# One launch of attention and a mixture of experts: who issues the transfers of w_down in the expert stage

## The edit

The two transfers of w_down of an expert are issued on ScalarE's queue. Those of experts 0 and 1 are issued by ScalarE at the start of the block, after the same wait for the memsets; those of expert e + 2 at the end of ScalarE's body of expert e. SyncE keeps gate and up and the slot table, and has no wait for the memsets any more.

```diff
         load_gu(0, 0)
         load_gu(1, 1)
-        sp.wait_ge(S["pads"], 5)
-        load_dn(0, 0)
-        load_dn(1, 1)
         sp.wait_ge(sem("table_part"), 16 * CHOICES)
...
         with sp.Fori(0, EXPERTS // 2 - 2) as i:
             for k in range(2):
                 load_gu(2 * i + k + 3, 1 - k)
-                load_dn(2 * i + k + 2, k)
         load_gu(EXPERTS - 1, 1)
-        load_dn(EXPERTS - 2, 0)
-        load_dn(EXPERTS - 1, 1)
...
     def _(act):
+        def load_dn(e, k):
+            if not (isinstance(e, int) and e < 2):
+                hold(act, S["dn_low"], e - 1)
+            down = a["w_down"][bass.ds(e, 1)].squeeze(0)
+            act.dma_start(dn_raw[k][:, 0, :], down[0:P, :]).then_inc(dn_in[k], 16)
+            act.dma_start(dn_raw[k][0:TAIL, 1, :], down[P:INNER, :]).then_inc(dn_in[k], 16)
...
             if not first:
                 weighted(e - 1, 1 - k)
-
+            if not (isinstance(e, int) and e + 2 >= EXPERTS):
+                load_dn(e + 2, k)
+
+        act.wait_ge(S["pads"], 5)
+        load_dn(0, 0)
+        load_dn(1, 1)
         high_rows(0, 0)
         every(body)(act)
```

## What the kernel has to compute

```python
g = jnp.einsum('ech,ehi->eci', buf, w_gate)        # 512 -> 176
u = jnp.einsum('ech,ehi->eci', buf, w_up)          # 512 -> 176
y = jnp.einsum('eci,eih->ech', silu(g) * u, w_down)  # 176 -> 512
out = zeros.at[rows].add(y[flat_e, p] * topk_w)
```

## Baseline

| | us |
|---|---|
| median of 3 runs | 3421.13 |
| the profiled execution: its own time | 3430.28 |
| the profiled execution: its span | 3428.5 |

### Profiler output for the unedited kernel

One profiled execution on the slowest core, in us unless ns is written; L12 is line 12 of the kernel. 1 busy time (PEld: TensorE's weight loads), 2 busy tenths in 40 slices (PEclk: granted clock), 3 DMA queues, 4 the chain that ended last, 5 costly groups with the idle time before them and its releaser, 6 DMA issues. The chain is left out here.

```text
span 3428.5 us, 70486 instructions
## 1 busy us (share of the span) xinstructions
PE 3070.2 (90%) x20864; PEld 2673.4 (78%) x20864; DVE 2377.8 (69%) x5266; ACT 1733.7 (51%) x4075; POOL 1811.4 (53%) x3269
## 2 busy tenths in 40 slices
PE   3389999998999998999999889999998858999997
PEld 1279999887888887888888778888887537777786
DVE  2366666767787877677788767777787616777775
ACT  2255665555555554555555455555554224555553
POOL 0053454435556654465555455565552456777775
PEclk8599999999999999999999999999999878999999
DMA  8411010112111111211111121111114348999997
GB/s 285 169 44 41 28 43 28 64 38 87 47 40 40 58 65 38 76 60 43 58 40 40 65 90 41 41 59 41 40 71 157 86 80 218 244 236 239 239 238 160
DMA packets 186355, 323.63 MB, mean 94 GB/s; under 512 B 27361, under 2 KB 105057, under 8 KB 176849
## 3 DMA queue, kind: packets, MB, share of 16 engines
q1 hardware_dynamic: 130096, 227.18, 19.4%
q0 software_dynamic: 41344, 75.72, 12.0%
q10 hardware_dynamic: 14752, 18.88, 1.6%
HBM read 227.28 MB, written 94.51 MB: 94 GB/s over the span
## 5 line engine op out<-in xcount | busy, mean ns | idle before, releaser
L716 POOL TENSOR_TENSOR attnT<-scaled,attnT 128x256 fp32r<-128x256 f32 x256 | 188.1, 735 | 755.0 <-ACT attnT L809 753.8
L983 DVE TENSOR_TENSOR pT<-bank,pT 128x512 fp32r<-128x512 f32 (+3 forms) x768 | 401.5, 551 | 59.4 <-ACT pT L822 57.0
L822 ACT ACTIVATE pT<-bank 128x512 fp32r<-128x512 f32 (+3 forms) x768 | 352.9, 500 | 169.9 <-PE bank L1294 169.6
L965 DVE TENSOR_REDUCE nmax<-psS 128x1 f32<-128x128 f32 (+7 forms) x512 | 383.8, 750 | 20.9 <-PE psS L1279 13.5
L796 ACT ACTIVATE probs<-psS,nmax 128x128 f32<-128x128 f32 (+7 forms) x512 | 389.0, 760 | 11.5 <-DVE nmax L965 11.4
L97 PE MATMUL bank<-pT,lat 128*128 128x256 f32 (+1 forms) x1280 | 368.7, 288 | 0.0
L98 PE MATMUL bank<-pT,lat 128*128 128x256 f32 (+1 forms) x1280 | 361.8, 283 | 0.0
L99 PE MATMUL bank<-pT,lat 128*128 128x256 f32 (+1 forms) x1280 | 360.7, 282 | 0.0
L97 PE MATMUL bank<-wqk,xnT 128*128 128x256 f32 x1024 | 308.9, 302 | 54.2 <-DVE kT L959 53.2
L1294 PE MATMUL bank<-ident,probs 128*128 128x128 f32 x2304 | 342.1, 276 | 7.4 <-DVE pT L983 7.1
L777 ACT ACTIVATE sq<-bank 128x512 f32<-128x512 f32 x256 | 153.5, 600 | 336.2 <-PE bank L99 333.6
(11 more groups left out here) (355 smaller groups left out, 9688.7 us busy)
## 6 DMA issues: line engine op xcount, KB each, us to landing
wqk<-wqk_split SPq DMA_DIRECT2D x32, 1280.0 KB, 6.1
wvo<-wvo_split SPq DMA_DIRECT2D x32, 1024.0 KB, 4.9
gu_raw<-in_w_gate SPq DMA_DIRECT2D x64, 352.0 KB, 4.7
gu_raw<-in_w_up SPq DMA_DIRECT2D x64, 352.0 KB, 6.4
dn_raw<-in_w_down SPq DMA_DIRECT2D x64, 256.0 KB, 3.7
xT_rows<-xrT SPq DMA_DIRECT2D x24, 512.0 KB, 2.6
xs<-xT_rows SPq DMA_DIRECT2D x6, 2048.0 KB, 10.5
wqk_split<-part ACTq DMA_DIRECT2D x10, 1024.0 KB, 7.8
```

What stands on the lines that cost most here:

```text
L716: nc.gpsimd.tensor_tensor(attnT[:, 1, h, at], scaled[u % 4][:], attnT[:, 0, h, at].bitcast(F32), ALU.subtract).then_inc(S["attn_low"], 1)
L822: nc.scalar.activation(pT[u % 2][:, 0, 4 * c:4 * c + k, (n % 2) * P:(n % 2 + 1) * P], psT[c][:, 0:k * P].rearrange("p (j q) -> p j q", q=P ...
L965: nc.vector.tensor_reduce(nmax[:, n % 4:n % 4 + 1], psS[:, n % 2, 0:(t + 1) * P], AX.X, ALU.max, negate=True).then_inc(S["max_made"], 1)
L983: nc.vector.tensor_tensor(pT[u % 2][:, 1][at], psT[c][:, 0:k * P].rearrange("p (j q) -> p j q", q=P), pT[u % 2][:, 0][at].bitcast(F32), AL ...
```

## Forecast, written ahead of the run

The prediction took TensorE and the DMA engines to be both full in the steady expert stage, so only the opening's net 6 us counted: 3421.1 - 6 = 3415 us, 8 times in 10 between 3405 and 3423.

## Measured

The edit cost 1.7% of the run time.

The kernel with the change takes 3479.52 us (median of 4 runs, 3477.80 to 3482.66) beside 3421.50 us for the kernel before: ratio 1.0172, 95% interval 1.0159 to 1.0185. It is 58 us slower. The profiled execution took 3482.66 us, its span is 3480.9 us.

A forecast was written before the change was run, and what follows sets the result against it.

The forecast's parts named there:

- Issued two experts ahead either way, so who issues them takes nothing off PE: Steady expert stage: w_down's transfers move the same bytes, so changing the issuer costs TensorE (PE, busy 48.96 to 50.00 of 50 us) nothing.
- PE is full from then on: Expert stage after the opening: TensorE stays full, so the opening's 6 us gain is kept to the end.
- ScalarE's issues, priced at 0.5 us each, fit into its idle time: Steady stage: some 1 us of issues per expert fits ScalarE's idle time, as it is busy 25 of 50 us.
- The opening, 8 us earlier for the slot table less 2 us for fuller queues, 6 us net: Start of expert stage: table issued 8.0 us earlier, 2 us lost to queueing and the first gather meeting w_down; 6 us gained.
- The way to a slower end that was named: Steady stage: w_down's own queue delays scatter landing 0.3 us per expert, 19 us less 6: 3434 us; slower by over 0.2%: 0.11.

## Afterwards

### Why the prediction was wrong

**The main cause.** The kernel became 58 us slower because w_down's 352 KB per expert are issued at the end of ScalarE's body, behind the weighting, and there they lengthen the landing of GpSimd's indirect scatter. That gate and up beside them have a part in it fits all runs and is not shown by itself. The scatters form a serial chain (scatter, landing of its second half, copy of the indices, next scatter) that was within some tenths of a microsecond of TensorE's pace. The landing of the second halves grew to 6.7 us in the median (5.5 us in the kernel with the new opening alone), the distance of two scatters from 8.91 to 9.94 us, and TensorE's busy time fell from 395 to 361 of 400 us. With the same late issues and few bytes in them (64 of 352 KB) the kernel took 3407.4 us; with all bytes, the same engine and the same queue, but issued between the silu and the high part of the product, it took 3416.7 us (3417.5 before). With all bytes late on SyncE's queue it took 3501.5 us.

**"Issued two experts ahead either way, so who issues them takes nothing off PE": wrong, and this is the step that failed.** It looked at when w_down is needed, and there was indeed no wait for it. It did not ask what its transfer would meet on the DMA engines, which the trace of the kernel before gave as 98 to 100% busy. Who issues them indeed took nothing off TensorE; the new moment, which the change brought with it, added 1.03 us to the distance of two scatters, and with it to every expert. A transfer that nobody waits for delayed one for which the whole chain waits.

**"PE is full from then on": half right.** The prediction let the opening's gain be kept to the end because TensorE was full. TensorE's own pace is 8.75 us per expert and the stage before ran at 8.91, but the chain of waits of the page ran over the scatter's landing, not over TensorE: two limits stood side by side. From 2865 to 2895 us of the kernel after TensorE is busy 30.00 of 30 us while the scatters already start 10.5 us apart. A full engine did not protect the stage, it only hid the second limit for some experts.

**ScalarE's issues, priced at 0.5 us each, fit into its idle time: right.** With both issues left on ScalarE, but earlier in its body, the time was that of before (ratio 1.0001), and one issue took 0.34 to 0.36 us.

**The opening, 8 us earlier for the slot table less 2 us for fuller queues, 6 us net: right in kind, too large.** The table landed 6.0 us earlier but the first gather took 2.2 us longer, so TensorE started 3.8 us earlier. With SyncE's new order in the opening alone, TensorE started 1.4 us earlier and the kernel took 3413.5 us beside 3417.5 us, a ratio of 0.9990 whose interval (0.9977 to 1.0003) includes no change.

**The way to a slower end that was named had the right place and the wrong size and cause.** It put the loss on the scatter's landing, 0.3 us per expert (a guess: no row was given for it), and on a third queue beside the two. The distance of the scatters grew by 1.03 us per expert, and the queue is not the reason: w_down over that third queue at the early place cost nothing, and w_down late on SyncE's old queue cost 84 us (3501.5 us). The Trainium skill, "DMA: Bandwidth & Descriptors", section "Queues, rings and completion order", says that each DMA engine takes turns between the queues that have work, a packet at a time. By that rule a third busy queue would leave GpSimd's a smaller share; in the run that used it at the early place GpSimd's queue kept its share (60.9% of the engines' time, 60.5% with two queues) and no loss is seen, so the moment of the bytes weighs more here than the number of queues.

**What stays open.** How the late bytes hold the slow rhythm is not settled. Once it has settled, w_down is issued 0.2 us behind the first half of the scatter, and in kernels without loss it is issued at -0.1 us (before), +0.2 us (between silu and high part) and +1.4 us (just ahead of the weighting). What sets the slow kernel apart is that gate and up start there too (+0.5 us, -3.1 us before). With most of w_down's bytes left out, gate and up at -0.6 us did no harm. So one of the two loads beside the scatter cost nothing and both together did; that it takes both fits all runs, but w_down late with gate and up held away from it was not tried. Nor was a chain without the wait between two scatters, as two experts may add into the same row at the same time. The Trainium skill, "DMA: Bandwidth & Descriptors", section "Rules for kernel authors", says that an accumulating DMA reads its destination and writes it later, and that another DMA's write to the same bytes that lands in between is lost; no run here shows that.

### What to carry to other kernels

When the DMA engines are near 100% busy, the moment of a transfer is a cost of its own: find the one transfer whose landing something waits for (here the scatter, which the chain of waits names), and do not let all prefetches start together beside it, however far ahead of their use they are. Here 352 KB beside the scatter cost nothing, and 1056 KB went with 1.03 us per expert. Before moving an issue to another engine, compare the instant at which its place in that queue comes up, and what stands in front of it: a place behind a wait for a third engine moves with that engine (here w_down went out with the scatter as soon as ScalarE had to wait for GpSimd's copy). Where two loops run at nearly the same pace (8.75 and 8.9 us here), what lengthens either one by more than their small difference is paid for by every turn.

### What the runs showed of the hardware

An indirect accumulating scatter of 128 rows of 2 KB landed 5.0 to 5.3 us after its issue on quiet DMA engines at the end of the kernel, in 5.7 us in the median with gate and up but little of w_down around it, in 5.9 us with all weights where the kernel before has them, in 7.0 us with w_down late on ScalarE's queue and in 6.6 us with it late on SyncE's. The second halves alone took 5.6, 5.5, 6.7 and 7.4 us in the last four, and the scatters started 8.75, 8.86, 9.94 and 10.45 us apart: the distance follows the landing of the second half wherever GpSimd's chain sets the pace. Over the same 400 us the DMA engines moved 239 GB/s before and 214 GB/s after: the longer landings lowered the total, as they lengthened the chain that starts the next transfers.
